# Cross-attention and routed FFN on eight cores: the high halves of Wv and Wo come by two converting transfers from GpSimd

## The chip, the cores and the metric

One Trainium2 chip, all 8 cores. Each core runs the same program on its own rows. The time of a run is the device time of the slowest core, in microseconds (us). The engines of a core are TensorE (PE in the rows; PEld is its weight load), VectorE (DVE), ScalarE (ACT), GpSimd (POOL) and SyncE (SP, which here only issues transfers).

## What is computed

```python
def reference(x, ctx, mask, Wq, Wk, Wv, Wo, W1, b1, A1, B1, R1, W2, b2, A2, B2, R2):
    x = x + xattn(layernorm(x), ctx, ctx, mask, Wq, Wk, Wv, Wo)
    x = x + ffn(layernorm(x), W1, b1, A1, B1, R1, W2, b2, A2, B2, R2)
    return x

def xattn(q_in, k_in, v_in, mask, Wq, Wk, Wv, Wo):   # 16 heads of 32
    q, k, v = q_in @ Wq, k_in @ Wk, v_in @ Wv         # per head
    p = softmax(where(mask == 0, -inf, q @ k.T / sqrt(32)))
    return concat_heads(p @ v) @ Wo.T

def ffn(x, ...):                                      # two routed low-rank layers
    h = relu(x @ W1 + b1 + sum_e gate1[e] * (x @ A1[e]) @ B1[e] / 8)
    return h @ W2 + b2 + sum_e gate2[e] * (h @ A2[e]) @ B2[e] / 8
```

x is 4 x 2048 x 512, the context 4 x 154 x 512, the hidden width 2048. All is float32.

## The kernel before

Each core takes 1024 rows of one batch in two tiles (t) of 512 rows, and each tile in four sub-tiles (s) of 128. To keep float32 accuracy, every matmul operand X is held in two planes of type fp32r: a high half HI (X rounded to fp32r) and a low half LO (X less HI). Each product is then three matmuls (HI·HI, HI·LO, LO·HI). For a weight the raw float32 values are loaded into the place of its LO plane. ScalarE copies them into the HI plane, which rounds them, and VectorE or GpSimd then writes raw less HI back over the raw values. `whi[...]` counts finished HI parts, `wlo[...]` finished LO parts and `loaded[...]` landed transfers.

The attention runs over 32 units u, one for each tile, group g of four heads, and sub-tile: u = 16t + 4g + s. Nothing is scheduled by a tool: every engine's instructions stand in the order in which `build` writes them, and semaphores join the engines. In a unit:

- PE: `score` (line 480) makes the unit's scores. For the first unit of a group in tile 0 it waits for `keys_placed[g]`. Then come the transposes of the probabilities of unit u-3 (`transpose_probs`, line 490), and the stages that the table `PLAN` puts into the unit: K, Q and V are projections, PV is probabilities times values, Y the output projection, X the transposes for the FFN.
- VectorE: `read_scores` (line 1129) takes the scores out of PSUM, `invert` the reciprocals of the sums, `take` the LO halves of a stage's result, `probs_lo` those of the transposed probabilities; then the work of `PREPARE_LO`.
- ScalarE: `take`, `probs_hi`, `exps` (line 880), then the work of the table `PREPARE_HI`. The copies of wv stand behind the units 2, 3 and 4, those of wo behind 13 to 16.
- GpSimd: `power` (line 1291, a power for the row norms), the LO halves of wk 1 to 3, `normalise(u)` (line 1338), and the work of the table `POOL`, with the LO halves of wv behind the units 2 to 4 and those of wo behind 14 to 17.
- SP issues every transfer of the program on one queue, in the order of the block at line 421: Wq group 0, the context, Wk group 0, xT, the mask, rows of x, the rest of Wq and Wk, more rows of x, the second mask, `wv_raw` (L436), `ar_raw` (L437), `b_raw` (L438). Then come eight small transfers each for the key groups 1, 2 and 3 (L444), which spread `k_parts` over `keys` inside SBUF and count `keys_placed[g]`. After these come xT of tile 1 (L447), `wo_raw` (L450) and the rows of x of tile 1 (L453).

wv and wo share one place, so wo may be loaded only when both V stages have run (`full["V"]` is 2). V reads wv from unit 6 on, Y reads wo from unit 21 on. When the attention is over, the FFN runs as one stream of matmuls on PE up to the end.

Of the kernel before, what the change touches and what calls it, by code (L numbers as in the profile page):

```python
# [52 lines left out]
HI, LO = 0, 1  # L53
# [4 lines left out]
def raw(ap):  # L58
# [45 lines left out]
PREPARE_HI = {  # L104
    0: [("wk", 3), ("wq", 1)],
    1: [("wq", 2)],
    2: [("lora", 0), ("wv", 0)],
    3: [("wv", 1), ("wv", 2)],
    4: [("wv", 3), ("wq", 3)],
    6: [("lora", 1)],  # L110
    7: [("lora", 2)],
    8: [("lora", 3)],
    9: [("xT", 1, 0)],
    10: [("xT", 1, 1), ("xT", 1, 2)],
    11: [("xT", 1, 3)],
    13: [("wo", 0)],
    14: [("wo", 1)],
    15: [("wo", 2)],
    16: [("wo", 3)],
    29: [("wf", 0)],  # L120
    31: [("wf", 1)],
}
# [93 lines left out]
def build(nc, xT, x, ctx, mask, Wq, Wk, Wv, Wo, Wf, AR12, Bb, out):  # L216
    with ExitStack() as stack:
        def sem(name):
            return stack.enter_context(nc.semaphore(name))
# [43 lines left out]
        wq = mem.place("wq", [P, G, 2, C, P], F32R)  # L263
# [9 lines left out]
        wo = mem.place("wo", [P, 2, C, D], F32R)  # L273
        wo_raw = mem.over(wo_at, "wo_raw", [P, 2, C, D], F32)
# [15 lines left out]
        wv = mem.over(wo_at, "wv", [P, 2, C, D], F32R)  # L290
        wv_raw = mem.over(wo_at, "wv_raw", [P, 2, C, D], F32)
# [25 lines left out]
        def wf(j, which, part):  # L317
            return wfa[:, j, which, part, :] if j < EARLY else wfb[:, j - EARLY, which, part, :]
# [20 lines left out]
        def z_bank(n):  # L339
            if n == 1:  # L340
# [4 lines left out]
        loaded = {n: sem(f"{n}_loaded") for n in  # L345
                  ["ctx", "wk0", "wk123", "wq0", "wq123", "wv", "wo", "xT1", "x1", "x1_again", "mask0", "mask1", "ar", "b",
                   "wf01", "wf2", "wf3", "wf5", "wf8", "wf12"]}
# [7 lines left out]
        whi = {n: sem(f"{n}_hi") for n in ("wk", "wq", "wv", "wo", "xT", "lora", "wf", "ctx")}  # L355
        wlo = {n: sem(f"{n}_lo") for n in ("wk", "wq", "wv", "wo", "xT", "lora", "wf", "ctx")}
        full = {n: sem(f"{n}_full") for n in ("M", "K", "Q", "V", "PV", "Y", "X")}
# [61 lines left out]
        with nc.Block() as block:  # L419
# [362 lines left out]
            def _(act):  # L782
                def copy(place, source):
                    return nc.scalar.activation(place, source, ACT.Copy)  # L784

                def prepare(a):

                    what = a[0]
                    if what == "wk":
                        g = a[1]  # L790
                        act.wait_ge(loaded["wk123" if g else "wk0"], 16)
                        copy(wk[:, g, HI, :, :], wk_raw[:, g, LO, :, :]).then_inc(whi["wk"], 1)
                    elif what == "wq":
                        act.wait_ge(lo["M"], a[1] + 1)
                        copy(wq[:, a[1], HI, :, :], wq_raw[:, a[1], LO, :, :]).then_inc(whi["wq"], 1)
                    elif what == "xT":
                        act.wait_ge(xT0_loaded[a[2]] if a[1] == 0 else loaded["xT1"], 16)
                        copy(xnT[:, HI, a[2], :], xT_raw[:, LO, a[2], :]).then_inc(whi["xT"], 1)
                    elif what == "lora":
                        if a[1] == 0:  # L800
                            act.wait_ge(loaded["ar"], 16)
                            act.wait_ge(zeros, 3)
                            copy(ar[:, :, 0:AR], ar_raw[:, :, :]).then_inc(whi["lora"], 1)
                        else:
                            act.wait_ge(loaded["b"], 16)
                            t, cols, whole = b_piece(a[1])
                            copy(t[:, cols], b_raw[:, whole]).then_inc(whi["lora"], 1)
                    elif what == "ctx":
                        act.wait_ge(loaded["ctx"], 16)
                        copy(ctxT[:, HI, :, :], ctx_raw[:, LO, :, :]).then_inc(whi["ctx"], 1)  # L810
                    elif what in ("wv", "wo"):
                        w, w_in = (wv, wv_raw) if what == "wv" else (wo, wo_raw)
                        act.wait_ge(loaded[what], 16)
                        copy(w[:, HI, a[1], :], w_in[:, LO, a[1], :]).then_inc(whi[what], 1)
                    elif what == "wf":
                        j = a[1]
                        name = {0: "wf01", 2: "wf2", 3: "wf3", 5: "wf5", 8: "wf8", 12: "wf12"}.get(j)
                        if name:
                            act.wait_ge(loaded[name], 16)
                        for which in range(2):  # L820
                            copy(wf(j, which, HI), wf_in(j, which)).then_inc(whi["wf"], 1)
# [468 lines left out]
            def _(pool):  # L1290
                def power(i, s, n):

                    pool.wait_ge(var_done, n)
                    nc.gpsimd.tensor_tensor(rstd[:, i, s:s + 1], var_eps[:, i, s:s + 1], minus_half[:, :], ALU.pow).then_inc(rstd_done, 1)  # L1294

                def prepare(a, u=None):

                    what = a[0]
                    if what == "wk":
                        g = a[1]  # L1300
                        pool.wait_ge(whi["wk"], g + 1)
                        nc.gpsimd.tensor_tensor(wk[:, g, LO, :, :], wk_raw[:, g, LO, :, :], raw(wk[:, g, HI, :, :]),
                                                ALU.subtract).then_inc(wlo["wk"], 1)
                    elif what == "lora":
                        t, cols, whole = b_piece(a[1])
                        pool.wait_ge(whi["lora"], a[1] + 1)
                        pool.wait_ge(wlo["lora"], a[1])

                        pool.wait_ge(probs_normed, u + 1)
                        nc.gpsimd.tensor_tensor(t[Q:2 * Q, cols], b_raw[Q:2 * Q, whole], raw(t[Q:2 * Q, cols]),  # L1310
                                                ALU.subtract).then_inc(wlo["lora"], 1)
                        pool.wait_ge(wlo["lora"], a[1] + 1)
                    elif what == "wf":
                        for which in range(2):
                            pool.wait_ge(whi["wf"], 2 * a[1] + which + 1)
                            nc.gpsimd.tensor_tensor(wf(a[1], which, LO), wf_in(a[1], which), raw(wf(a[1], which, HI)),
                                                    ALU.subtract).then_inc(wlo["wf"], 1)
                    elif what == "xT":
                        _, t, c = a
                        pool.wait_ge(whi["xT"], t * C + c + 1)  # L1320
                        pool.wait_ge(wlo["xT"], t * C + c)
                        nc.gpsimd.tensor_tensor(xnT[:, LO, c, :], xT_raw[:, LO, c, :], raw(xnT[:, HI, c, :]),
                                                ALU.subtract).then_inc(wlo["xT"], 1)
                    elif what == "y":

                        s = a[1]
                        pool.wait_ge(y1_copied, s + 1)
                        nc.gpsimd.tensor_tensor(xrow0[:, s, :], xrow0[:, s, :], xn[:, s, :],
                                                ALU.add).then_inc(y1_added, 1)
                    elif what == "ln":  # L1330
                        power(TILES, a[1], ATT_VARS + a[1] + 1)
                    else:
                        w, w_in = (wv, wv_raw) if what == "wv" else (wo, wo_raw)
                        pool.wait_ge(whi[what], a[1] + 1)
                        nc.gpsimd.tensor_tensor(w[:, LO, a[1], :], w_in[:, LO, a[1], :], raw(w[:, HI, a[1], :]),
                                                ALU.subtract).then_inc(wlo[what], 1)

# [23 lines left out]
                nc.gpsimd.memset(raw(vals[:, :, :, :, :]), 0.0).then_inc(zeros, 1)  # L1361
                nc.gpsimd.memset(raw(ar[:, :, :]), 0.0).then_inc(zeros, 1)
                power(0, 0, 1)
                prepare(("wk", 1))
                prepare(("wk", 2))
                for u in range(ALL_UNITS):
                    for a in POWERS.get(u, ()):
                        if a[0] == "stats":
                            power(a[1], a[2], subs(a[1], a[2]))
                        else:  # L1370
                            prepare(a)
                    normalise(u)
                    for a in POOL.get(u, ()):
                        prepare(a, u)
                    if u == 12:
                        pool.wait_ge(wlo["lora"], LORA)
                        nc.gpsimd.memset(raw(zs[:, :, :, :]), 0.0).then_inc(ident_step, 1)
                        pool.wait_ge(ident_step, 2)
                        nc.gpsimd.memset(raw(zs[:, :, 0:2, ER:ER + 1]), 1.0).then_inc(zeros, 1)
# [64 lines left out]
```

## Time and profile before

| | us |
|---|---|
| median of 3 runs (lowest to highest) | 378.7 (377.9 to 380.1) |
| the profiled execution, its own time | 377.66 |
| its span on the slowest core, core 5 | 375.9 |
| spans of the 8 cores | 368.9 to 375.9 |
| busy on core 5: PE, VectorE, ScalarE, GpSimd | 355.9, 186.3, 158.4, 98.0 |
| bytes read from HBM by core 5 | 20.25 MB |

How to read it: PE is busy for 95% of the span, but this is an average over a start that waits for transfers (0 to 40 us), the attention (to some 155 us, with VectorE and ScalarE busy for most of the first 100), and an FFN in which the other engines have little to do. The chain of waits, which follows back from the last instruction what released each step, tells which of them counts at each moment. The granted clock is the share of full speed at which TensorE was let run.

### The profile page before, as it was taken

Reading aid. Unit: us, or ns where it says so; the run is one execution under the profiler, and the core shown is the slowest. Engines: PE = TensorE matmul, PEld = TensorE weight load, DVE = VectorE, ACT = ScalarE, POOL = GpSimd, SP = SyncE. Lnnn points to the kernel's source line nnn. Section 1 sums busy time; section 2 is a strip of 40 time slices with the busy share of each in tenths; the row PEclk is TensorE's granted clock in tenths of the full one; section 3 lists DMA queues with packets and bytes.
Section 4 is the critical chain, followed back from the end, with each engine's and each line's share of the span. In section 5 each row is a group of like instructions: output and inputs, shape, how many; then the busy total and the mean of one; then the engine's idle time right before and its main releaser. Section 6 shows DMA issues by size and latency. Waiting matters only on the chain.

```text
span 375.9 us, 4885 instructions; the slowest of 8 cores (368.9 to 375.9 us)
## 1 busy us (share of the span) xinstructions
PE 355.9 (95%) x1674; PEld 288.1 (77%) x1674; DVE 186.3 (50%) x567; ACT 158.4 (42%) x457; POOL 98.0 (26%) x119
## 2 busy tenths in 40 slices
PE   7776998989999999999999999999999999999995
PEld 7555877758888777887887787778677787878774
DVE  4779699889888995434253434223441010101024
ACT  2767788988887896302131313123211010101020
POOL 9165667749566575000000000000000000000000
PEclk9999799899999999999899999999999999999999
DMA  6995105300003023008930000000020000000002
GB/s 147 310 294 125 45 2 215 122 2 0 1 3 113 0 51 120 0 0 252 347 127 2 0 1 2 0 0 2 0 113 0 0 2 0 0 0 2 0 0 112
DMA packets 12471, 23.59 MB, mean 63 GB/s; under 512 B 960, under 2 KB 3520, under 8 KB 11968
## 3 DMA queue, kind: packets, MB, share of 16 engines
q1 hardware_dynamic: 12448, 23.30, 20.3%
q8 instruction: 13, 0.21, 0.2%
q14 instruction: 10, 0.08, 0.1%
HBM read 20.25 MB, written 2.10 MB: 59 GB/s over the span
## 4 chain that ended last, share of the span: by engine, by line
PE 75%; DVE 10%; DMA 5%; SPq 3%; ACT 3%; issue 2%; POOL 1%; DVEq 0%; ACTq 0%
PE bank L672 23%; PE bank L635 23%; PE bank L572 15%; PE bank L654 4%; DMA wk_raw<-Wk 3%; DVE probs L1146 3%; PE bank L486 2%; PE bank L643 2%; PE bank L496 2%; SPq L444 1%; DVE pT L994 1%; ACT probs L887 1%; DMA keys<-k_parts 1%; PE bank L602 1%; DVE qT L994 1%
## 5 line engine op out<-in xcount | busy, mean ns | idle before, releaser
L1176 DVE SCALAR_TENSOR_TENSOR hid_pair<-bank,hid_pair 128x512 fp32r<-128x512 f32 x30 | 20.6, 691 | 125.9 <-ACT hid_pair L928 125.9
L928 ACT ACTIVATE hid_pair<-bank 128x512 fp32r<-128x512 f32 x30 | 17.8, 598 | 148.4 <-PE bank L643 148.4
L635 PE MATMUL bank<-xnT,wf_late 128*128 128x512 f32 x312 | 77.7, 397 | 0.0
L635 PEld LDWEIGHTS bank<-xnT,wf_late 128*128 128x128 f32 x312 | 59.2, 190 | 15.4
L672 PE MATMUL bank<-wf_late,hid_pair 128*128 128x512 f32 x288 | 70.9, 393 | 0.0
L672 PEld LDWEIGHTS bank<-wf_late,hid_pair 128*128 128x128 f32 x288 | 54.2, 189 | 12.1
L887 ACT ACTIVATE probs<-probs,neg_top 128x154 f32<-128x154 f32 x128 | 52.5, 416 | 5.9 <-DVE neg_top L1146 5.7
L1146 DVE CUSTOM_DVE_ANT_0 probs<-bank,bias,rstd 128x154 f32<-128x154 f32 x128 | 40.7, 374 | 11.5 <-PE bank L486 9.8
L1344 POOL TENSOR_TENSOR normed<-probs,inv_total 128x512 f32<-128x512 f32 x32 | 33.4, 1043 | 37.2 <-DVE inv_total L1155 35.3
L486 PE MATMUL bank<-keys,qT 128*128 128x308 f32 x128 | 27.7, 328 | 4.8 <-DMA keys<-k_parts 2.7
L1294 POOL TENSOR_TENSOR rstd<-var_eps,minus_half 128x1 f32<-128x1 f32 x16 | 10.3, 644 | 77.8 <-DVE var_eps L1065 66.2
L486 PEld LDWEIGHTS bank<-keys,qT 128*128 128x128 f32 x128 | 21.0, 194 | 11.7 <-DVE neg_top L1146 5.9
L572 PE MATMUL bank<-xnT,wq 128*128 128x512 f32 x96 | 26.4, 425 | 1.1 <-DVE wq L994 1.1
L572 PE MATMUL bank<-pT,vals 128*128 128x512 f32 x96 | 26.5, 420 | 0.8 <-DVE pT L994 0.8
L887 ACT ACTIVATION_READ_ACCUMULATOR probs<-probs,neg_top 128x1 f32 x128 | 24.5, 192 | 0.0
L572 PE MATMUL bank<-wo,oT 128*128 128x512 f32 x96 | 23.4, 398 | 0.0
L994 DVE TENSOR_TENSOR pT<-bank,pT 128x512 fp32r<-128x512 f32 x32 | 21.9, 684 | 3.0 <-ACT pT L784 2.7
L572 PEld LDWEIGHTS bank<-xnT,wq 128*128 128x128 f32 x96 | 18.8, 203 | 5.3 <-issue 1.3
L572 PEld LDWEIGHTS bank<-pT,vals 128*128 128x128 f32 x96 | 18.1, 198 | 4.9 <-DVE pT L994 1.4
L572 PEld LDWEIGHTS bank<-wo,oT 128*128 128x128 f32 x96 | 18.1, 191 | 3.5
L784 ACT ACTIVATE pT<-bank 128x512 fp32r<-128x512 f32 x32 | 19.0, 594 | 4.1 <-PE bank L499 3.9
L496 PE MATMUL bank<-ident,normed 128*128 128x128 f32 x128 | 19.6, 277 | 0.0
(123 smaller groups left out, 492.1 us busy)
## 6 DMA issues: line engine op xcount, KB each, us to landing
wf_late_raw<-Wf SPq DMA_DIRECT2D x2, 2048.0 KB, 20.5
out<-xrow SPq DMA_DIRECT2D x8, 256.0 KB, 2.1
wf_late_raw<-Wf SPq DMA_DIRECT2D x1, 1536.0 KB, 12.3
xT_raw<-xT SPq DMA_DIRECT2D x4, 256.0 KB, 8.5
xrow<-x SPq DMA_DIRECT2D x4, 256.0 KB, 13.0
wv_raw<-Wv SPq DMA_DIRECT2D x1, 1024.0 KB, 18.1
xT_raw<-xT SPq DMA_DIRECT2D x1, 1024.0 KB, 5.9
wo_raw<-Wo SPq DMA_DIRECT2D x1, 1024.0 KB, 9.5
```

Of the source, the lines that this page charges most:

```text
L486: last = pe.matmul(score_bank[p][:, 0:PAIR], qT[:, g % 2, p, s * P:(s + 1) * P], keys[:, g, p, j, :], start=(j == HI), stop=(j == LO))
L496: pe.transpose(p_bank[u % 2][:, h * P:(h + 1) * P], normed[:, u % RING, h * P:(h + 1) * P], ident[:, :])
L572: last = pe.matmul(place[:, 0:cols], *pairs[n], start=(n == 0), stop=(n == len(pairs) - 1))
L635: pe.matmul(f1_bank[j % 2][:, :], wf(j, 0, i)[:, c * P:(c + 1) * P], xnT[:, k, c, :], start=(n == 0), stop=False)
L672: pe.matmul(y_bank[s][:, :], hid(j, i)[:, s * P:(s + 1) * P], wf(j, 1, k), start=(j == 0 and (i, k) == PARTS[0]), stop=False)
L784: return nc.scalar.activation(place, source, ACT.Copy)
L887: last = nc.scalar.activation(own, own, ACT.Exp, bias=neg_top[:, u % DEPTH, h:h + 1], scale=-1.0, accum_out=total[:, u % DEPTH, h:h + 1])
L928: nc.scalar.activation(hid(j, HI), f1_bank[j % 2][:, :], ACT.Relu).then_inc(h_hi, 1)
L994: return nc.vector.tensor_tensor(place, whole, raw(high), ALU.subtract)
L1146: last = nc.vector.tensor_tensor_reduce(out=probs[:, u % DEPTH, h, :], in0=score_bank[h // 2][:, cols], in1=bias[:, t, s, :], scale=rstd[: ...
L1176: nc.vector.scalar_tensor_tensor(out=hid(j, LO), in0=f1_bank[j % 2][:, :], scalar=0.0, in1=raw(hid(j, HI)), op0=ALU.max, op1=ALU.subtract) ...
L1344: nc.gpsimd.tensor_tensor(own[:, 0:HG * P].rearrange("p (h k) -> p h k", h=HG), probs[:, u % DEPTH, :, 0:P], inv.to_broadcast([P, HG, P]), ...
```

## The change

Two transfers are added on GpSimd's own queue. Each reads a whole weight (1 MB) from HBM and writes it into the HI plane, converting float32 to fp32r on the way. The eight ScalarE copies of 128x512 that wrote these planes go. SP's loads of the raw values stay, so Wv and Wo are each read twice. GpSimd's LO subtractions of wv and wo now wait for both loads, where they waited for a ScalarE copy.

```diff
 PREPARE_HI = {
-    2: [("lora", 0), ("wv", 0)],
-    3: [("wv", 1), ("wv", 2)],
+    2: [("lora", 0)],
...
@@ scalar, prepare
-                    elif what in ("wv", "wo"):
-                        w, w_in = (wv, wv_raw) if what == "wv" else (wo, wo_raw)
-                        act.wait_ge(loaded[what], 16)
-                        copy(w[:, HI, a[1], :], w_in[:, LO, a[1], :]).then_inc(whi[what], 1)
@@ gpsimd, prepare
-                        pool.wait_ge(whi[what], a[1] + 1)
+                        pool.wait_ge(loaded[what], 16)
+                        pool.wait_ge(whi[what], 16)
@@ gpsimd, program
                 power(0, 0, 1)
+                nc.gpsimd.dma_start(wv[:, HI, :, :], Wv).then_inc(whi["wv"], 16)
                 prepare(("wk", 1))
...
                     for a in POOL.get(u, ()):
                         prepare(a, u)
+                    if u == 8:
+                        pool.wait_ge(full["V"], 2)
+                        nc.gpsimd.dma_start(wo[:, HI, :, :], Wo).then_inc(whi["wo"], 16)
```

GpSimd's order at the start of the program, before. `rstd` is the power for the row norms, `wk` the LO halves of Wk, `normed` the normalised probabilities:

```order
L1362 MEMSET ar 128x1320
L1294 TENSOR_TENSOR rstd<-var_eps,minus_half 128x1
L1302 TENSOR_TENSOR wk<-wk_raw,wk 128x512 x2
L1294 TENSOR_TENSOR rstd<-var_eps,minus_half 128x1
L1302 TENSOR_TENSOR wk<-wk_raw,wk 128x512
L1344 TENSOR_TENSOR normed<-probs,inv_total 128x512
```

The same place of GpSimd with the change (line numbers are those of the changed file):

```order
L1354 MEMSET ar 128x1320
L1285 TENSOR_TENSOR rstd<-var_eps,minus_half 128x1
L1356 DMA wv<-Wv 128x2048
L1293 TENSOR_TENSOR wk<-wk_raw,wk 128x512 x2
L1285 TENSOR_TENSOR rstd<-var_eps,minus_half 128x1
L1293 TENSOR_TENSOR wk<-wk_raw,wk 128x512
L1336 TENSOR_TENSOR normed<-probs,inv_total 128x512
```

The transfer of Wv now stands between the first power and the LO halves of wk 1 and 2. The transfer of Wo stands in the same way behind the low-rank piece of unit 8 and ahead of `normalise(9)`.

ScalarE's order from the end of unit 2 to the start of unit 4, before:

```order
L784 ACTIVATE ar<-ar_raw 128x20x28
L784 ACTIVATE wv<-wv_raw 128x512
L784 ACTIVATE qT<-bank 64x512 x2
L784 ACTIVATE pT<-bank 128x4x128
L887 ACTIVATE probs,total<-probs,neg_top 128x154 x4
L784 ACTIVATE wv<-wv_raw 128x512 x2
L784 ACTIVATE k_parts<-bank 128x154
```

The same place of ScalarE with the change:

```order
L779 ACTIVATE ar<-ar_raw 128x20x28
L779 ACTIVATE qT<-bank 64x512 x2
L779 ACTIVATE pT<-bank 128x4x128
L878 ACTIVATE probs,total<-probs,neg_top 128x154 x4
L779 ACTIVATE k_parts<-bank 128x154
```

Three of the eight copies are gone here; the queries (`qT`) now follow the copy of `ar` at once. Nothing moves on PE, VectorE or SP.

## Rows read from the trace of the kernel before

**Rows 1.** Chain of waits, core 5, first 92 us: start, duration, what.

```profile
8.47 12.71 DMA wk_raw<-Wk
...
32.37 4.49 DMA keys<-k_parts
...
91.48 2.81 PE bank L572 x12
```

**Rows 2.** Timeline of PE, scores of unit 4, core 5: start, duration, instruction, [idle before].

```profile
36.90 1.39 PE L486 MATMUL bank<-keys,qT 128*128 128x308 f32 x4 [2.71 <-DMA keys<-k_parts]
```

**Rows 3.** The same unit on cores 0 and 3, in this order.

```profile
40.00 0.83 PE L486 MATMUL bank<-keys,qT 128*128 128x308 f32 x4 [3.12 <-DMA keys<-k_parts]
...
34.01 0.52 PE L486 MATMUL bank<-keys,qT 128*128 128x308 f32 x2 [1.68 <-DVE qT L994]
```

**Rows 4.** Spans and mean granted clock of three cores.

```profile
core 0: 375.2 us, clock 0.986
...
core 3: 368.9 us, clock 0.991
...
core 5: 375.9 us, clock 0.975
```

**Rows 5.** Issues on SP's queue, core 5: start, duration.

```profile
11.89 2.17 SPq L436 DMA_DIRECT2D wv_raw<-Wv  x1
14.10 0.86 SPq L437 DMA_DIRECT2D ar_raw<-AR  x1
15.01 2.15 SPq L438 DMA_DIRECT2D b_raw<-Bb  x1
```

**Rows 6.** Transfers of core 5: count, KB each, median us from issue to landing.

```profile
wv_raw<-Wv SPq DMA_DIRECT2D x1, 1024.0 KB, 18.1
...
b_raw<-Bb SPq DMA_DIRECT2D x1, 960.0 KB, 20.2
keys<-k_parts SPq DMA_DIRECT2D x24, 38.5 KB, 2.2
...
ar_raw<-AR SPq DMA_DIRECT2D x1, 280.0 KB, 17.3
```

**Rows 7.** Windows, core 5: PE, PEld, DVE, ACT, POOL, granted clock, transfer share, GB/s.

```profile
20.00:25.00 5.00, 2.84 (x20) 2.34 (x19) 3.47 (x13) 3.80 (x12) 3.10 (x4) 1.00 1.03 316
...
30.00:35.00 5.00, 4.19 (x29) 3.67 (x27) 4.49 (x24) 4.85 (x15) 1.96 (x4) 1.00 0.59 139
...
70.00:75.00 5.00, 5.00 (x31) 4.46 (x30) 3.86 (x14) 4.47 (x17) 4.68 (x6) 0.96 0.02 6
```

**Rows 8.** Timeline of GpSimd, core 5.

```profile
19.21 0.56 POOL L1294 TENSOR_TENSOR rstd<-var_eps,minus_half 128x1 f32<-128x1 f32 x1 [8.34 <-DVE var_eps L1035]
21.90 2.52 POOL L1302 TENSOR_TENSOR wk<-wk_raw,wk 128x512 fp32r<-128x512 f32 x2 [2.14 <-ACT wk L784]
...
36.46 1.28 POOL L1335 TENSOR_TENSOR wv<-wv_raw,wv 128x512 fp32r<-128x512 f32 x1
...
62.33 1.28 POOL L1310 TENSOR_TENSOR b2s<-b_raw,b2s 32x512 fp32r<-32x512 f32 x1 [0.17 <-POOL normed L1346]
65.36 1.04 POOL L1344 TENSOR_TENSOR normed<-probs,inv_total 128x512 f32<-128x512 f32 x1 [1.75 <-issue]
...
85.75 1.29 POOL L1335 TENSOR_TENSOR wo<-wo_raw,wo 128x512 fp32r<-128x512 f32 x1
```

**Rows 9.** ScalarE's copies of wv and wo, by tile: duration ns min/median/max, first and last start.

```profile
L784 ACT ACTIVATE wv<-wv_raw x4: 612/619/620, 33.1 to 41.5; 128x512 fp32r<-128x512 f32 x4
...
L784 ACT ACTIVATE wo<-wo_raw x4: 615/616/619, 76.9 to 88.5; 128x512 fp32r<-128x512 f32 x4
```

**Rows 10.** Timeline, core 5: ScalarE's copy of ar, then VectorE's low halves of the queries.

```profile
32.49 0.66 ACT L784 ACTIVATE ar<-ar_raw 128x560 fp32r<-128x560 f32 x1
...
35.10 1.41 DVE L994 TENSOR_TENSOR qT<-bank,qT 64x512 fp32r<-64x512 f32 x2
...
79.25 1.41 DVE L994 TENSOR_TENSOR qT<-bank,qT 64x512 fp32r<-64x512 f32 x2
```

More of the change, by code:

```diff
@@ L106 @@
     1: [("wq", 2)],
-    2: [("lora", 0), ("wv", 0)],
-    3: [("wv", 1), ("wv", 2)],
-    4: [("wv", 3), ("wq", 3)],
+    2: [("lora", 0)],
+    4: [("wq", 3)],
     6: [("lora", 1)],
@@ L115 @@
     11: [("xT", 1, 3)],
[L116 to L119, printed above, removed]
     29: [("wf", 0)],
```

## Prediction

> **What bounds the kernel now.** I read the chain of waits first. In the first 40 us it runs through transfers: it waits for the rest of Wk, which lands at 21.2, and later, from 32.37 to 36.86, for the last small transfer of key group 1 [rows 1]. PE has nothing to do for 2.71 us before the scores of unit 4, which start at 36.90 as soon as these keys are there [rows 2]. From 91.48 on the chain is matmuls. So a delay of unit 4 early on moves all that stands behind it, and the engines that feed PE matter only up to some 90 us.
>
> The cores differ here, and this matters because the slowest one is timed. On core 0 unit 4 also waits for the keys and starts at 40.00; on core 3 it waits for VectorE's low half of the queries and starts at 34.01 [rows 3]. Cores 0 and 3 lie 6.0 us apart at this unit and 6.3 us at the end (375.2 against 368.9) [rows 4]. A delay at unit 4 is thus kept to the end, nearly one for one. Core 5 starts the unit 3.1 us ahead of core 0 and yet ends 0.7 later, at a lower clock (0.975 against 0.986): the clock can move a core by a few us the other way.
>
> Why do the keys come late? SP issues everything on one queue. `wv_raw` is issued at 11.89, `ar_raw` at 14.10, `b_raw` at 15.01 [rows 5]; with 18.1, 17.3 and 20.2 us from issue they land at 30.0, 31.4 and 35.2 [rows 6]. The key transfers stand behind them. The last one of group 1 takes 4.49 us from issue [rows 1] where the median of all 24 is 2.2 [rows 6], and it lands at 36.86, 1.7 us after `b_raw`. So what holds unit 4 on core 5 is the rest of the initial load. From 20 to 25 us the transfer engines are full (share 1.03, 316 GB/s); from 30 to 35 they are at 0.59 and 139 GB/s, the tail in which some engines have run out [rows 7].
>
> **The change part by part.**
>
> *Eight ScalarE copies go.* Each is 0.61 to 0.62 us long [rows 9], so 8 x 0.62 = 4.9 us of ScalarE's work (158.4 us of 375.9 busy). On the path they are worth little. The first of wv stands between ar (32.49) and the queries, but VectorE takes the queries up at 35.10 with no idle time ahead of it [rows 10], so it is not ScalarE that it waits for. The copies behind units 3 and 4 run while PE waits for the keys. Those of wo lie at 76.9 to 88.5 [rows 9], and there too VectorE goes on to the queries (79.25) without idle time [rows 10]. I take 0 for the gain. The bounds are 0 and 4.9 us, the latter if ScalarE were the last at each of the eight.
>
> *The transfer of Wv comes in.* GpSimd issues it after its first power, at 19.21 + 0.56 = 19.8 us [rows 8]. At this time the engines are full and 15 us of SP's queue still lies ahead. 1,048,576 bytes more at 316 GB/s are 3.3 us of all 16 engines [rows 7]. The new transfer has its own queue and doesn't wait behind SP's. If it is served beside SP's, it is through before `b_raw`, and every byte of it comes ahead of the keys. Then `b_raw` lands near 35.2 + 3.3 = 38.5, the keys of group 1 near 40.2, and unit 4 starts at 40.2 in place of 36.9: **+3.3 us**. No row shows a transfer that GpSimd issues, nor one that converts. Bounds: 0, if it moves only in gaps that SP leaves; and 7.5 us, if its megabyte moves at the 139 GB/s of the tail [rows 7]. I take 3.3, since the plain load of the same weight, of the same shape, runs in the full stretch.
>
> The Trainium skill ("DMA: Bandwidth & Descriptors", section "Issuing engines are not separate DMA queues") says that transfers started by ScalarE, SyncE and GpSimd end up on the same 16 engines and interleave. No run here shows it yet; it speaks against the lower bound of 0. The same page (section "Anatomy of one DMA", the GpSimd path) has 2.0 us plus bytes / 436e3 for one transfer; as an estimate from it, the moving part is 2.4 us, and the sum below would be 381.1.
>
> *What else the delay reaches.* `ar_raw` lands later too, at some 34.7. ScalarE, in order, then stands at the copy of ar where it ran at 32.49 without waiting, and the queries behind it are late by some 2 us; this ends before 40.2, so the keys cover it. If they did not, it would cost these 2 us. GpSimd takes up the low half of wv at 36.46 [rows 8]. It now waits for both loads: `wv_raw` moves to some 33.3, the converted half lands around then, so there are 3 us to spare. If the converted half came later than that, GpSimd would stand there with `normalise(3)` queued behind it, and PE's transposes of unit 3 would wait for that.
>
> *GpSimd's time to issue.* Between its power and the low half of wk, on which the stage K1 waits, GpSimd is idle for 2.14 us [rows 8]. SP's issues take 0.86 to 2.17 us [rows 5]. I take 1 us, which this idle time hides on core 5. What goes beyond 2.1 us delays wk and with it K1 and the keys' issue one for one, but as the keys land behind `b_raw` anyway, the first 3 us of this are covered.
>
> *The transfer of Wo.* It is issued behind the low-rank piece of unit 8 (62.33 + 1.28 = 63.6), in an idle stretch of 1.75 us ahead of `normalise(9)`, and it is needed by the low half of wo at 85.75 [rows 8]. The engines are nearly empty from 70 us on (0.02) [rows 7]. Cost 0; the 22 us to its first reader hide it.
>
> *Sum.* Profiled execution 377.66 + 3.3 - 0 = 381.0. This execution lies 1.0 below the median of the three runs, 378.7, so for a median I forecast **382.0 us**, of which the span is some 379.
>
> **The rivals.**
>
> *A: it moves in the gaps.* The tail at a share of 0.59 has room for a megabyte, and if SP's queue is served first, the keys are not late. ScalarE's lost copies bring nothing either, so the time stays: 378.7, or up to 380.5 if only half is hidden. For it: the room in the tail [rows 7]. Against it: the room comes from engines that have run out, and from 20 to 25 us there is none, while the new transfer starts at 20.8.
>
> *B: faster.* ScalarE is the last in places from 45 to 90 us, and the copies were on the path there. The mechanism: the copies of wo stand ahead of the queries and the transposed probabilities of units 13 to 16; with them gone, ScalarE hands over 0.5 us earlier in each, and the keys cost nothing (rival A holds). Half of the eight copies on the path give 378.7 - 2.5 = 376.2. It decides if the transfer costs less than 2.5 us. Against it: VectorE showed no idle time ahead of its low halves of the queries [rows 10].
>
> *C: the converting transfer is slow.* At the tail's rate, its megabyte costs 7.5 us in place of 3.3, `b_raw` and the keys go with it, and the low half of wv waits as well: 378.7 + 7.5 = 386.2. It decides from the point at which converting takes an engine twice as long per byte.
>
> **How the numbers follow.** Forecast (380.7 to 383.5) 0.58; A 0.20; B 0.07; C, with all costs between 5 and 7.5 us, 0.15. The range goes from A's 378.5 to 385.5, which cuts off most of B and the upper part of C, some 0.15 in all. About 0.5% (1.9 us) is what a measurement of this kernel can tell from no change. Faster by more than that: B, 0.07. Within it (376.8 to 380.6): A and a little of the forecast's lower end, 0.22. Slower: the rest, 0.71.
>
> **What would show it.** Right, if in the profile after `b_raw` lands 3 us later from its issue (some 23.5 in place of 20.2), if PE's wait ahead of unit 4 grows from 2.71 to some 6 us and still names the keys, if the transfer engines' share from 30 to 35 us is well above 0.59, and if the distance from unit 4 to the end is as before. ScalarE's busy time falls by 4.9 us in each case, and shows nothing by itself. Wrong, if the keys come as before (A or B), if the wait ahead of unit 4 names VectorE's queries or GpSimd, or if PE waits in another place, such as the V stages behind GpSimd's low halves of wv.

## The result, and the profile after

The changed kernel takes 380.2 us (median of 20 runs; the kernel before, beside it, 377.8). The ratio is 1.0074, with a 95% interval of 1.0054 to 1.0094: slower by 2.8 us (0.0074 x 377.8; the two medians lie 2.4 apart), where +3.3 was forecast. The profiled execution took 378.13 us; its slowest core is now core 2, so rows of after are of core 2 unless said otherwise, and its lines have numbers 5 to 9 lower.

The page of the kernel after, engines' busy time and the new queue:

```profile
span 376.3 us, 4888 instructions; the slowest of 8 cores (371.7 to 376.3 us)
...
PE 355.0 (94%) x1674; PEld 288.4 (77%) x1674; DVE 186.7 (50%) x567; ACT 155.1 (41%) x449; POOL 99.2 (26%) x121
...
q0 software_dynamic: 288, 2.10, 1.7%
```

ScalarE has eight instructions fewer and 3.3 us less to do (158.4 to 155.1, core 5 before and core 2 after; the means of the eight cores are the same two numbers), and the end comes later all the same. The new queue carries the two megabytes that GpSimd issues.

Spans and mean granted clock after, for [rows 4]:

```profile
core 0: 372.1 us, clock 0.995
...
core 2: 376.3 us, clock 0.975
core 3: 371.7 us, clock 0.995
...
core 5: 371.8 us, clock 0.991
```

Cores 0 and 3, which lay 6.3 us apart, now lie 0.4 apart, and at unit 4 0.2 apart (37.65 and 37.47).

SP's issues on core 2 after, for [rows 5]:

```profile
11.75 1.98 SPq L431 DMA_DIRECT2D wv_raw<-Wv  x1
13.78 0.61 SPq L432 DMA_DIRECT2D ar_raw<-AR  x1
14.43 2.51 SPq L433 DMA_DIRECT2D b_raw<-Bb  x1
```

SP issues these as before, and it starts on the keys no later (25.6 to 27.6 us on the eight cores, 25.1 to 29.8 before). Transfers of core 2 after (count, KB each, median us from issue to landing), which answer to [rows 6]:

```profile
wv_raw<-Wv SPq DMA_DIRECT2D x1, 1024.0 KB, 18.6
wv<-Wv POOLq DMA_DIRECT2D x1, 1024.0 KB, 12.6
...
wo<-Wo POOLq DMA_DIRECT2D x1, 1024.0 KB, 10.3
...
b_raw<-Bb SPq DMA_DIRECT2D x1, 960.0 KB, 22.9
keys<-k_parts SPq DMA_DIRECT2D x24, 38.5 KB, 2.4
...
ar_raw<-AR SPq DMA_DIRECT2D x1, 280.0 KB, 19.8
```

`b_raw` takes 22.9 us here. Over the eight cores it takes 22.0 on average (20.2 to 22.9), against 18.9 before (17.5 to 20.7): 3.1 us more. `ar_raw` takes 2.8 more on average (16.1 to 18.9) and `wv_raw` 2.3 (16.8 to 19.1).

Windows of core 2 after (PE, PEld, DVE, ACT, POOL, granted clock, transfer share, GB/s), for [rows 7]:

```profile
20.00:25.00 5.00, 3.60 (x17) 3.04 (x17) 3.52 (x13) 3.91 (x12) 4.40 (x5) 0.79 0.97 317
25.00:30.00 5.00, 4.23 (x26) 3.88 (x25) 4.04 (x15) 2.04 (x9) 2.27 (x3) 0.87 1.05 318
30.00:35.00 5.00, 4.66 (x31) 4.04 (x29) 4.48 (x20) 3.88 (x13) 2.42 (x4) 1.00 0.92 216
```

The full stretch now reaches to 35 us: a share of 0.90 to 0.97 from 30 to 35 us on the eight cores, where 0.30 to 0.73 was. Averaged over the cores, the three windows carry 316, 227 and 105 GB/s before, and 330, 306 and 200 after. The sum of the differences, 188 GB/s over 5 us, is 0.94 MB of the 1.05 that the change adds.

Timeline of PE, scores of unit 4, after, on cores 2, 0 and 7 in this order; it answers to [rows 2, 3]:

```profile
38.99 1.40 PE L481 MATMUL bank<-keys,qT 128*128 128x308 f32 x4 [4.34 <-DMA keys<-k_parts]
...
37.65 1.39 PE L481 MATMUL bank<-keys,qT 128*128 128x308 f32 x4 [4.62 <-DMA keys<-k_parts]
...
39.47 1.39 PE L481 MATMUL bank<-keys,qT 128*128 128x308 f32 x4 [6.04 <-DMA keys<-k_parts]
```

All eight cores now wait for the keys here, for 4.3 to 6.2 us. Before, three did (cores 0, 5 and 6), and the other five waited some 1.7 us for VectorE's queries. Unit 4 starts at 38.2 on average (37.4 to 39.5), before at 35.9 (33.9 to 40.0).

Windows of core 7 after, around its wait (columns as for [rows 7]):

```profile
34.00:38.00 4.00, 0.00 (x0) 0.00 (x0) 2.97 (x7) 3.57 (x12) 2.58 (x3) 1.00 0.69 156
38.00:42.00 4.00, 2.53 (x10) 2.50 (x11) 1.47 (x10) 0.33 (x2) 0.01 (x1) 0.59 0.14 34
42.00:46.00 4.00, 4.00 (x11) 3.08 (x11) 1.45 (x3) 2.71 (x10) 4.00 (x4) 0.56 0.17 42
```

PE does nothing from 34 to 38 us, and when it goes on it runs mostly at the lower of its two clock levels, 1.2 GHz (granted clock 0.59 and 0.56). Before, core 7 waited 1.69 us there and kept its full clock. From 30 to 50 us the mean granted clock of the eight cores is 0.86 after and 0.91 before.

The chain of waits of core 2 after, first 40 us, for [rows 1]:

```profile
7.49 12.95 DMA wk_raw<-Wk
...
32.98 5.96 DMA keys<-k_parts
38.99 1.40 PE bank L481 x4
```

The last key transfer of the group takes 5.96 us from issue, where it took 4.49, and lands at 38.94. `b_raw` lands at 14.43 + 22.9 = 37.3, still 1.6 us ahead of it.

GpSimd after, for [rows 8]:

```profile
19.84 0.75 POOL L1356 DMA_DIRECT2D wv<-Wv  x1
21.18 2.50 POOL L1293 TENSOR_TENSOR wk<-wk_raw,wk 128x512 fp32r<-128x512 f32 x2 [0.60 <-ACT wk L779]
...
36.94 1.27 POOL L1327 TENSOR_TENSOR wv<-wv_raw,wv 128x512 fp32r<-128x512 f32 x1
...
65.19 0.62 POOL L1370 DMA_DIRECT2D wo<-Wo  x1 [0.31 <-PE bank L494]
```

The issues cost GpSimd 0.75 and 0.62 us. The first leaves 0.60 us of idle time ahead of `wk`, which still waits for ScalarE. The low half of wv starts without a wait.

ScalarE's copy of ar, then VectorE's low halves of the queries, after, for [rows 10]:

```profile
33.59 0.68 ACT L779 ACTIVATE ar<-ar_raw 128x560 fp32r<-128x560 f32 x1 [0.52 <-DMA ar_raw<-AR]
...
35.57 1.41 DVE L985 TENSOR_TENSOR qT<-bank,qT 64x512 fp32r<-64x512 f32 x2
```

ScalarE stands 0.52 us for `ar_raw`. The queries are done at 36.98, 2.0 us ahead of the keys.

### The profile page after: what moved, and what is told of

The parts are those of the page before. It is cut to its first block, busy times and chain, and to the rows that moved or that the text cites. A ratio compares the mean times of both kernels' runs of the same rounds, so it can differ in the third digit from the quotient of the medians.

```text
span 376.3 us, 4888 instructions; the slowest of 8 cores (371.7 to 376.3 us)
## 1 busy us (share of the span) xinstructions
PE 355.0 (94%) x1674; PEld 288.4 (77%) x1674; DVE 186.7 (50%) x567; ACT 155.1 (41%) x449; POOL 99.2 (26%) x121
## 4 chain that ended last, share of the span: by engine, by line
PE 79%; DVE 8%; DMA 7%; SPq 3%; issue 1%; ACT 0%; POOL 0%; DVEq 0%; ACTq 0%
PE bank L667 23%; PE bank L630 23%; PE bank L567 18%; PE bank L649 4%; DMA wk_raw<-Wk 3%; PE bank L481 3%; DVE probs L1137 3%; PE bank L491 2%; PE bank L638 2%; DMA xT_raw<-xT 2%; DMA keys<-k_parts 2%; SPq L439 1%; DVE pT L985 1%; PE bank L597 1%; PE bank L494 1%
## 5 line engine op out<-in xcount | busy, mean ns | idle before, releaser
L1167 DVE SCALAR_TENSOR_TENSOR hid_pair<-bank,hid_pair 128x512 fp32r<-128x512 f32 x30 | 20.7, 691 | 123.6 <-ACT hid_pair L919 123.6
L630 PE MATMUL bank<-xnT,wf_late 128*128 128x512 f32 x312 | 76.9, 395 | 0.0
L1336 POOL TENSOR_TENSOR normed<-probs,inv_total 128x512 f32<-128x512 f32 x32 | 33.3, 1042 | 40.0 <-DVE inv_total L1146 39.9
L481 PEld LDWEIGHTS bank<-keys,qT 128*128 128x128 f32 x128 | 22.0, 203 | 12.9 <-DVE neg_top L1137 5.3
L1285 POOL TENSOR_TENSOR rstd<-var_eps,minus_half 128x1 f32<-128x1 f32 x16 | 10.3, 644 | 75.5 <-DVE var_eps L1056 63.7
L779 ACT ACTIVATE pT<-bank 128x512 fp32r<-128x512 f32 x32 | 19.1, 596 | 6.9 <-PE bank L494 6.8
## 6 DMA issues: line engine op xcount, KB each, us to landing
wf_late_raw<-Wf SPq DMA_DIRECT2D x2, 2048.0 KB, 20.7
wv_raw<-Wv SPq DMA_DIRECT2D x1, 1024.0 KB, 18.6
```

The source lines that it names most:

```text
L481: last = pe.matmul(score_bank[p][:, 0:PAIR], qT[:, g % 2, p, s * P:(s + 1) * P], keys[:, g, p, j, :], start=(j == HI), stop=(j == LO))
L630: pe.matmul(f1_bank[j % 2][:, :], wf(j, 0, i)[:, c * P:(c + 1) * P], xnT[:, k, c, :], start=(n == 0), stop=False)
L1167: nc.vector.scalar_tensor_tensor(out=hid(j, LO), in0=f1_bank[j % 2][:, :], scalar=0.0, in1=raw(hid(j, HI)), op0=ALU.max, op1=ALU.subtract) ...
L1336: nc.gpsimd.tensor_tensor(own[:, 0:HG * P].rearrange("p (h k) -> p h k", h=HG), probs[:, u % DEPTH, :, 0:P], inv.to_broadcast([P, HG, P]), ...
```

## The experiments

The theory is **traffic**: the megabyte of Wv goes ahead of the rest of the initial load, the keys of group 1 come later, and PE starts unit 4 later. The rivals are that ScalarE's removed copies count, that converting is slow, that the transfer of Wo costs, or that the wait of GpSimd does. Ratios are to the kernel before, run on the same chip, with 95% intervals.

**The transfer of Wo alone**, with Wv as before:

```
-    13: [("wo", 0)],
-    14: [("wo", 1)],
-    15: [("wo", 2)],
-    16: [("wo", 3)],
...
+                    if u == 8:
+                        pool.wait_ge(full["V"], 2)
+                        nc.gpsimd.dma_start(wo[:, HI, :, :], Wo).then_inc(whi["wo"], 16)
```

> Only Wo comes by the converting transfer; Wv is copied by ScalarE as before. Traffic theory (the added megabyte of Wv delays the keys): the keys come as before, ratio to the kernel before 0.997 to 1.003, and PE's wait ahead of unit 4 on the cores that wait for keys stays at 2 to 4 us. Rival (the transfer of Wo costs as well, since it shares the engines with the load of xT for tile 1): ratio 1.003 to 1.006. Rival (the four copies of Wo were on the path): ratio under 0.997.

Measured: 0.9993 (0.9967 to 1.0020). Four cores wait for the keys at unit 4 (1.8 to 4.7 us). Four copies less and a megabyte more after 65 us change nothing that can be measured.

**The transfer of Wv alone**, with Wo as before:

```
-    2: [("lora", 0), ("wv", 0)],
-    3: [("wv", 1), ("wv", 2)],
-    4: [("wv", 3), ("wq", 3)],
+    2: [("lora", 0)],
+    4: [("wq", 3)],
...
+                nc.gpsimd.dma_start(wv[:, HI, :, :], Wv).then_inc(whi["wv"], 16)
```

> Only Wv comes by the converting transfer; Wo is copied by ScalarE as before. Traffic theory: the whole cost of the change is here, ratio 1.006 to 1.010, PE waits 4 to 6 us for keys ahead of unit 4 on all cores, and b_raw lands some 22 us after its issue where it was 17.5 to 21. Rival (the cost is spread over both transfers): ratio 1.002 to 1.005.

Measured: 1.0080 (1.0051 to 1.0108), the whole cost. The scores of unit 4 on its slowest core, core 0:

```profile
41.57 1.40 PE L485 MATMUL bank<-keys,qT 128*128 128x308 f32 x4 [6.38 <-DMA keys<-k_parts]
```

All eight cores wait for the keys, 3.7 to 6.6 us. The mean of the eight cores' spans, over the runs compared, is 374.9 us with Wv's transfer and 372.1 before: 2.8 us more, close to the later landing of `b_raw`.

**Neither the copies nor the transfers**: GpSimd sets the high halves to zero instead, so the kernel leaves out the high parts of these products, with as many matmuls as before.

```
-    2: [("lora", 0), ("wv", 0)],
-    3: [("wv", 1), ("wv", 2)],
-    4: [("wv", 3), ("wq", 3)],
+    2: [("lora", 0)],
+    4: [("wq", 3)],
-    13: [("wo", 0)],
-    14: [("wo", 1)],
-    15: [("wo", 2)],
-    16: [("wo", 3)],
...
+                nc.gpsimd.memset(raw(wv[:, HI, :, :]), 0.0).then_inc(whi["wv"], 1)
...
+                        nc.gpsimd.memset(raw(wo[:, HI, :, :]), 0.0).then_inc(whi["wo"], 1)
```

> Neither the eight ScalarE copies nor the two transfers; GpSimd clears the high halves of wv and wo instead (at the start and behind unit 8), so the products leave out their high parts. It shows what the copies alone are worth. Theory (they are off the path): ratio 0.997 to 1.002, ScalarE's busy time lower by 3 to 5 us. Rival (ScalarE was last in places): 0.990 to 0.996, a gain that the extra traffic then overspends.

The page's line of busy time:

```profile
PE 353.6 (95%) x1674; PEld 285.3 (76%) x1674; DVE 187.2 (50%) x567; ACT 154.8 (41%) x449; POOL 101.7 (27%) x121
```

Measured: 0.9989 (0.9966 to 1.0013). ScalarE is rid of its eight copies, nothing is paid in transfers, and the end stays where it was. The copies lay off the path, as far as the interval tells: at most 1.3 us (0.0034 of 377) could be theirs.

**A plain transfer added**: all copies stay, and GpSimd moves the same megabyte without converting it, to a place where nobody reads it:

```
+                nc.gpsimd.dma_start(spare[:, :, :], Wv).then_inc(spare_loaded, 16)
...
+                    if u == 0:
+                        dve.wait_ge(spare_loaded, 16)
```

> The kernel before, all eight ScalarE copies kept, plus one plain (not converting) transfer of Wv that GpSimd issues at the same place into room that nobody reads yet. Traffic theory: the bytes alone make the cost, ratio 1.005 to 1.010, PE waits 4 to 6 us for the keys, and the transfer takes 11 to 14 us from issue to landing as the converting one does. Rival (the conversion slows the engines): ratio 1.000 to 1.004, landing clearly sooner than 12 us.

The transfer on its slowest core, and the scores of unit 4 on core 2:

```profile
spare<-Wv POOLq DMA_DIRECT2D x1, 1024.0 KB, 15.6
```

```profile
40.36 1.39 PE L488 MATMUL bank<-keys,qT 128*128 128x308 f32 x4 [6.19 <-DMA keys<-k_parts]
```

Measured: 1.0104 (1.0079 to 1.0129), a little above the expected range, and so is the time to landing. All eight cores wait for the keys (2.8 to 6.7 us), and `b_raw` takes 22.0 us on average, as in the change. The bytes alone make the cost, and the converting transfer (11.6 to 13.6 us from issue to landing in the change, 10.7 to 15.7 in the run with Wv alone) was no slower than the plain one (13.7 to 15.6). VectorE's new wait for it shows no idle time.

**Half the bytes**, against the kernel after: two of Wv's four row blocks by transfer, two by ScalarE, and Wo by transfer:

```
-                nc.gpsimd.dma_start(wv[:, HI, :, :], Wv).then_inc(whi["wv"], 16)
+                nc.gpsimd.dma_start(wv[:, HI, 0:2, :], Wv[:, 0:2, :]).then_inc(whi["wv"], 16)
```

> The changed kernel, with half of Wv (its first two row blocks, 512 KB) by the transfer and the other half copied by ScalarE; Wo by its transfer. Traffic theory (cost in proportion to the bytes ahead of the keys): half of the cost, ratio 1.002 to 1.006. Rival (a fixed cost of a GpSimd transfer): the whole, ratio 1.006 to 1.010.

Measured: 1.0023 (0.9999 to 1.0047), with waits for the keys of 2.5 to 4.6 us on seven cores. It lies between none and all, as a price by the byte would have it, and a fixed price for the transfer (1.006 or more) is excluded; the interval tells a half neither from a quarter nor from nothing. `b_raw` takes 19.9 us on average, 1.0 more than before where the whole megabyte made it 3.1.

**The change, with `b_raw` issued behind the keys of group 1** (the edit is to the kernel after):

```
-                sp.dma_start(b_raw[:, :], Bb).then_inc(loaded["b"], 16)
...
+                    if g == 1:
+                        sp.dma_start(b_raw[:, :], Bb).then_inc(loaded["b"], 16)
```

> The changed kernel, with the load of b_raw issued behind the key transfers of group 1. Traffic theory: 960 KB are taken from ahead of the keys and 1,024 KB are added, so the keys come about as in the kernel before: ratio 0.997 to 1.002. Rival (GpSimd's transfer hurts in another way than by standing ahead of the keys): ratio 1.004 to 1.008.

The scores of unit 4 on its slowest core, core 2:

```profile
36.72 0.52 PE L482 MATMUL bank<-keys,qT 128*128 128x308 f32 x2 [1.70 <-DVE qT L986]
```

Measured: 1.0006 (0.9986 to 1.0027). No core waits for the keys at unit 4, and the kernel is as fast as the kernel before, though the added megabyte is still moved. So most of the cost came from the place of the keys in the queue, behind bytes that came later. Whether all of it did is open: beside the kernel before with the same move, at 0.9973 in the next run, 0.0033 is left, from two chips and hardly beyond the two intervals (about 0.003 together).

**The kernel before, with the same move of `b_raw`** (the same edit):

> The kernel before, with the load of b_raw (960 KB) issued behind the eight key transfers of group 1 in place of ahead of them. Traffic theory: the keys of group 1 no longer stand behind a megabyte on SP's queue, so no core waits for keys ahead of unit 4 by more than 0.5 us and all start it near 34 to 35.5 us, held by VectorE's low half of the queries; the slowest core gains 1 to 3 us, ratio 0.992 to 0.997. Rival (the keys are late by their own small pieces, or something else holds the slow cores): ratio 0.998 to 1.002.

The scores of unit 4 on its slowest core, core 5:

```profile
37.75 0.52 PE L487 MATMUL bank<-keys,qT 128*128 128x308 f32 x2 [1.70 <-DVE qT L995]
```

Measured: 0.9973 (0.9952 to 0.9995), 375.96 us beside 376.61, a gain smaller than expected; the ratio falls between the ranges of the theory and of the rival. No core waits for the keys here either, but the next wait, for VectorE's queries, is only some 1 to 2 us shorter than the one that went, and only three cores had it. Two cores start the unit later than the expected 35.5 (36.4 and 37.8). Its ratio is the lowest of this study.

**Wv's transfer issued late**, against the kernel after: once the keys of group 1 are in place, with the first low half of wv moved behind unit 3:

```
-    2: [("wv", 0)],
-    3: [("wv", 1), ("wv", 2)],
+    3: [("wv", 0), ("wv", 1), ("wv", 2)],
...
-                nc.gpsimd.dma_start(wv[:, HI, :, :], Wv).then_inc(whi["wv"], 16)
...
+                    if u == 2:
+                        pool.wait_ge(keys_placed[1], PLACED)
+                        nc.gpsimd.dma_start(wv[:, HI, :, :], Wv).then_inc(whi["wv"], 16)
```

> The changed kernel, with the transfer of Wv issued only when the keys of group 1 are in place (behind unit 2 on GpSimd), and the first low half of wv moved from behind unit 2 to behind unit 3. Traffic theory: the same bytes move, but none ahead of the keys, so the cost goes: ratio to the kernel before 0.997 to 1.003, PE's waits ahead of unit 4 as in the kernel before. Rival (GpSimd's waiting for the converted half, or the issue itself, costs the time): ratio 1.004 or more, since GpSimd now waits longer for it.

Measured: 1.0091 (1.0065 to 1.0118). This expectation failed. GpSimd on core 4, the slowest:

```profile
37.30 0.75 POOL L1368 DMA_DIRECT2D wv<-Wv  x1
...
44.28 3.78 POOL L1326 TENSOR_TENSOR wv<-wv_raw,wv 128x512 fp32r<-128x512 f32 x3 [2.37 <-DMA wv<-Wv]
48.02 1.50 POOL L1335 TENSOR_TENSOR normed<-probs,inv_total 128x512 f32<-128x512 f32 x1
...
49.80 1.27 POOL L1326 TENSOR_TENSOR wv<-wv_raw,wv 128x512 fp32r<-128x512 f32 x1
```

PE on core 4, the stage V behind it:

```profile
51.12 1.65 PE L566 MATMUL bank<-wv,ctxT 128*128 128x512 f32 x3 [2.02 <-POOL wv L1326]
```

Unit 4 no longer waits as in the change (one core waits for keys, 1.86 us). But the transfer lands at 44.2 (37.30 + 6.9), GpSimd stands for it (1.25 to 3.01 us on all eight cores), with the normalising of unit 4 and the last low half of wv queued behind, and PE waits 1.6 to 2.0 us for this low half, on every core. One wait took the place of the other: the mean of the eight spans is 2.2 us above that of the kernel before (374.4 against 372.2).

**The moved low half alone**, since that run had two edits: the kernel before with only the new order of the low halves:

```
-    2: [("wv", 0)],
-    3: [("wv", 1), ("wv", 2)],
+    3: [("wv", 0), ("wv", 1), ("wv", 2)],
```

> The kernel before, with one thing moved: GpSimd makes the first low half of wv behind unit 3, together with the second and third, where it stood behind unit 2. No transfer is added, ScalarE keeps its copies. The run with the late transfer of Wv made this same move, and its cost has two possible causes. Theory (GpSimd's wait for the late transfer, 1.25 to 3.01 us on the eight cores, is what costs): the order alone costs little, a ratio of 0.998 to 1.004, and PE waits under 1 us for the last low half of wv ahead of the V stage where it waited 1.58 to 2.03 us with the late transfer. Rival (the order alone puts one more low half of 1.3 us ahead of unit 4's normalising, and that is the cost): a ratio of 1.005 to 1.010, with the same 1.6 to 2.0 us of waiting ahead of V.

The stage V on PE, cores 0 and 3 in this order:

```profile
45.07 3.16 PE L571 MATMUL bank<-wv,ctxT 128*128 128x512 f32 x12
...
47.41 0.97 PE L571 MATMUL bank<-wv,ctxT 128*128 128x512 f32 x3 [1.88 <-POOL wv L1334]
```

Measured: 1.0009 (0.9974 to 1.0044). Six cores wait 0.3 us or less for the last low half, as core 0, and two wait 1.88, as core 3, where under 1 us was expected. So the order leaves little room by itself, but most of the late transfer's cost goes with the wait for it.

## Where the prediction was right, and where it missed

- **The time.** The difference came out near: 2.8 us by the ratio, 2.4 by the medians, for 3.3. The time itself did not: 380.2 for 382.0, since the kernel before had a median of 378.7 in three runs and of 377.8 in the twenty beside the change. By itself 380.2 lies under the forecast's 380.7 to 383.5 and within rival A's 378.7 to 380.5, so the time does not tell the two apart. The keys' waits and the plain transfer do. For the profiled execution 381.0 was forecast and 378.13 measured, only 0.5 above the one before; single executions lie too far apart (377.5 to 382.8 but for one of 390.4) to test a term of 3 us.
- **What bounds the kernel.** Right: the copies' work was worth nothing that can be measured (0.9989 without copies and without transfers), and a later landing of the keys moves the end.
- **The transfer of Wv, +3.3 us.** The sign and the place were right. The term measured 2.8 us at the end and 3.1 us in `b_raw`'s landing, but 2.3 us at the start of unit 4. The stretch from 30 to 35 us took in (200 - 105) GB/s x 5 us = 0.48 MB more, but by staying full longer, which is the delay itself and not a gap filled. The Trainium skill ("DMA: Bandwidth & Descriptors", section "Issuing engines are not separate DMA queues") has transfers of GpSimd and SyncE interleave on the same 16 engines; the plain transfer, after which `b_raw` landed 3.1 us later and the keys with it, agrees. The estimate of 2.4 us for the moving part, from that page of the Trainium skill (section "Anatomy of one DMA"), comes as near to the 2.8 at the end as the 3.3 from the row does; in `b_raw`'s landing the 3.3 comes nearer.
- **The state that the delay meets.** Here the prediction worked with core 5, on which the wait was to grow from 2.71 to 6 us and unit 4 to move from 36.9 to 40.2. The wait became 4.3 to 6.2 us, but unit 4 starts at 37.4 to 39.5, and on core 5 itself at 37.41, after 4.29. The cores move against each other from one execution to the next. What moved is the whole field, and the five cores that had not waited for the keys now do.
- **"Kept to the end, nearly one for one".** Near in size, but not by one cause. In the two profiled executions unit 4 moved by 2.3 us on average and the first matmul of the FFN by 2.1 (143.6 to 145.7), so the delay is kept as far as there. The mean of the eight spans moved only from 372.7 to 373.8; behind the start of the FFN the execution before had lost clock (0.93 to 0.96 on cores 4 to 7 from 145 to 200 us, where all eight cores after have 1.00). No cause for that is on record.
- **The clock, for which the sum has no term.** The granted clock from 30 to 50 us averages 0.83 to 0.86 in the profiles of the three kernels with the whole megabyte ahead of the keys and 0.90 to 0.94 in those of the other eight. Over the runs with Wv's transfer alone and with the plain transfer the mean span is 2.8 and 2.7 us longer than that of the kernel before, and the mean granted clock is lower by 0.0046 and 0.0027. A straight line through the cores of these runs has 2.1 to 2.2 us of span for each 0.01 of clock; as an estimate from it, 1.0 and 0.6 us go with the clock, and 1.9 and 2.1 us are left for the delay itself. That the longer wait lowered the clock is argued from the windows of core 7 and from these averages; no run held the clock fixed.
- **ScalarE's 4.9 us.** Mis-sized: its busy time fell by 3.3. On core 5 before, the instruction behind a copy starts 0.52 us after it, so 0.8 of the 1.6 us are overlap that was counted twice; the rest is not traced. As the term on the path was 0, this reached nothing. One reading for that 0 was wrong. The copies behind units 3 and 4 do not run while PE waits for the keys: on core 5 that wait ends at 36.90, and these copies start at 36.91 and 41.52. That they cost nothing rests on the run without them. The copies behind unit 3, before:

```profile
36.91 1.14 ACT L784 ACTIVATE wv<-wv_raw 128x512 fp32r<-128x512 f32 x2
```

- **What else the delay reaches.** `ar_raw` was forecast at 34.7 with a stall of 2 us; on core 2 it landed at 13.78 + 19.8 = 33.6 with a stall of 0.52, and the eight cores stall 0.5 to 2.7 us, covered by the keys. `wv_raw` was to move to 33.3 and landed at 11.75 + 18.6 = 30.4, on average 2.3 us later; it stands earlier in the queue than `b_raw`, so probably fewer of the new bytes went ahead of it. The converted half landed at 32.4, and the low half of wv found both. The 3 us to spare were 4.5 on core 2 (32.4 to 36.94).
- **GpSimd's issue, 1 us.** 0.75 us, hidden.
- **The transfer of Wo, 0.** Shown: 0.9993 by itself. In the change it landed at 65.19 + 10.3 = 75.5.
- **The rivals.** A (in the gaps) falls with the keys' waits on all eight cores and with the cost of the plain transfer, B (copies on the path) with the run without copies, C (converting is slow) with the plain transfer, which is no faster. GpSimd standing for the converted half, which C and the part on the delay allow for, did not happen in the change. It did in the run with the late transfer.

## What to carry to other kernels

A second load of the same weights is paid for in the stretch where the transfer engines are full, by whatever is queued last there, and here that was a 38 KB transfer that PE needed, not the megabyte itself. So look at what stands behind the new bytes and ahead of the next wait: where a small transfer that an engine waits for stands behind a large one that nobody needs yet, change their order before any work is moved to the transfer engines. And count the clock in: here PE's granted clock was lower behind the longer waits (0.86 for 0.91 from 30 to 50 us). A transfer moved out of the full stretch must still be there before its first reader, and the engine that waits for it holds back all that is queued on it.

## What the runs showed of the hardware that was not expected

A transfer that converts from float32 to fp32r on its way showed no price over a plain one: ratios of 1.0080 (1.0051 to 1.0108) against 1.0104 (1.0079 to 1.0129), and 10.7 to 15.7 us from issue to landing against 13.7 to 15.6 in the same full stretch. The landing times are the weaker evidence, as half the megabyte took 10.0 to 13.6 us there, hardly less than the whole. Issued after the keys, when fewer loads are under way, the converted megabyte took 5.7 to 7.5 us.

From 25 to 30 us the engines' share was already 0.92 to 1.01 before the change, at 200 to 255 GB/s, and yet they moved 293 to 318 GB/s after it. A share near 1 did not mean that no bytes could be added: part of the megabyte went into a stretch that looked full, which the forecast's 316 GB/s on top of it did not allow for. That this is why the term came out at 2.8 and not 3.3 is argued only.
